# A two-block transformer on one Trainium2 core: bf16 slot map, routing choice in three pieces, results sent out by pieces, and a re-ordered attention start

## The chip, the cores and the metric

The kernel runs on one core of one Trainium2 chip. The metric is the device time of one execution in microseconds, lower is better. A profiled execution has a span, from its first to its last instruction, and a little time around it.

## The reference, cut to what matters

Sixteen sequences of 256 tokens with 128 channels pass through six sublayers, each behind a layer norm without weights. `_L0_ffn_ref` is itself an attention (16 heads of 8 channels, over all keys) followed by eight small experts; `_L0_attn_ref` is a causal attention with one shared key and value head; `_L1_ffn_ref` sends each token to its two best of eight experts; `_L1_attn_ref` is a decay scan with a gate.

```python
x = L0_attn_x                                             # 16 x 256 x 128
x = x + 0.5 * _L0_ffn_ref(_layernorm(x, axis=-1), ...)    # attention over all keys, then 8 small experts
x = x + _L0_attn_ref(_layernorm(x, axis=-1), ...)         # causal attention, rotary by head
x = x + 0.5 * _L0_ffn_ref(_layernorm(x, axis=-1), ...)
x = x + 0.5 * _L1_ffn_ref(_layernorm(x, axis=-1), ...)    # routed experts, top 2 of 8
x = x + _L1_attn_ref(_layernorm(x, axis=-1), ...)         # decay scan
x = x + 0.5 * _L1_ffn_ref(_layernorm(x, axis=-1), ...)
return x
...
def _L1_ffn_ref(x, gate_w, gate_b, ...):
    logits = jnp.einsum('bsh,he->bse', x, gate_w) + gate_b
    topv, topi = jax.lax.top_k(logits, TOPK)
    probs = jax.nn.softmax(topv, axis=-1)
    out = jnp.zeros_like(x)
    for e in range(E):
        we = jnp.sum(probs * (topi == e), axis=-1)
        out = out + we[..., None] * _expert_ffn(x, w1[e], ...)
    return out
```

## The kernel before, in words

`build` runs the stages one after the other, with a barrier of all engines between them: `setup`; `attention`, `route`, `experts_dense` (first sublayer); `attention` with `causal` set (second); `attention`, `route`, `experts_dense` (third); `route` with dispatch, `slot_map`, `experts_routed`, `combine` (fourth); `state_mix`, `state_out` (fifth); `route`, `slot_map`, `experts_routed`, `combine` again (sixth); then `dump` writes the result (L1931). Within a stage each engine has an order of its own, written out by hand, and engines wait for each other on semaphores. `m.x` holds the 4096 tokens as 32 tiles of 128.

**Attention.** One step `c` is a sequence, and it has two units `n` of eight heads. Queries and keys are split into three bf16 parts, stored to the DRAM tensor `qk_rows` (`store`, L647 and L649, six DMAs for a sequence) and read back with 48 part-channels on the partitions (`load`, L659, four DMAs: query and key for each half of the heads; partitions 0 to 47 and 64 to 111). A head's 256 tokens are 512 bytes in a row of `qk_rows`, and heads of the two halves alternate there. TensorE multiplies queries by keys by rows (`row_scores`, L729), VectorE takes the row maxima (L979, causal L975), POOL splits them (L584), TensorE turns them (`turn_max`, L754), ScalarE copies them (`copy_shift`, L906), and SP writes them into two further rows of the queries (`store_shift`, L666). Only with these can TensorE compute the scores by columns (`col_scores`, L743), whose exponential is ScalarE's (L891). Before the loop over the 32 units, `row_scores` runs ahead by LEAD = 22 heads: heads 0 to 15 are sequence 0, from head 16 on it needs the load of sequence 1; `turn_max(0)` stands ahead of head 16 and `turn_max(1)` behind head 21. SP's queue at the start is: store and load of sequences 0, 1 and 2, then `store_shift(0)` and `store_shift(1)`.

**Route.** Logits of eight groups of four tiles; VectorE picks the two best experts in four quarters (`pick`, L1228 to L1243; waits for two groups each), ScalarE takes an exponential of the gap (L1172), VectorE makes the two shares (`share`, L1249 to L1255). With dispatch it then counts tokens by expert (L1131, L1132), gives each choice a slot (L1282 to L1311), and multiplies the biases by the owners of the slot tiles on TensorE (L1149), which ScalarE copies (L1193); the last two shares stand at the end.

**Slot map.** The inverse of the slot list, as a sum of one-hot products: for eight groups of eight tiles of choices VectorE writes `at_hi` (slot tile, L1494), `at_lo` (row in it, L1497) and `picked` (token number where `at_hi` is one, L1500), all in f32; TensorE adds `at_lo` times `picked` into PSUM (L1465), where an f32 product shows as two records each of weights and matmul.

**Combine.** Eight loads of 512 KB bring the two results of every token (L1708); VectorE adds each tile, scaled by its share (L1719, 64 instructions). `dump` then sends all 2 MB out in one DMA.

The lines on which the order of an attention's start rests are these:

```python
for c in range(EARLY):
    store(c)
    load(c)
store_shift(0)
store_shift(1)
```

## Time and profile before

| | us |
|---|---|
| median of 3 runs | 1714.79 (1712.63 to 1716.02) |
| profiled execution | 1712.98 |
| its span | 1711.2 |

Busy shares of the span: TensorE matmul 79%, its weight load 57%, VectorE 68%, ScalarE 54%, POOL 41%. The mean granted clock of TensorE is 0.871 of full speed. The chain that ended last covers only the last combine, as the barriers cut it there; so each stage is read by itself, with the work of each engine in its window and the order of the instructions in time. Stages last from barrier to barrier, and what one loses or gains moves everything behind it.

### The profile page before, as it was taken

How to read it: one execution, taken by the hardware profiler on the slowest of the kernel's cores; microseconds unless marked ns; L12 is line 12 of the kernel's file. 1: busy time of each engine (PE TensorE's matmuls, PEld its weight loads, DVE VectorE, ACT ScalarE, POOL GpSimd, SP SyncE). 2: the span in 40 equal slices, each digit the busy share in tenths (PEclk: the TensorE clock that was granted, in tenths of full speed). 3: DMA queues.
4: the chain of work that ended last, by engine and by line, in shares of the span. 5: the costliest groups of instructions: out<-in, count | busy, mean ns of one | idle time of the engine just before them, and what ended most of it. 6: DMA issues, size and time to landing. Idle time of an engine off the chain costs nothing. (4 is left out here: it accounts for less than half of the span.)

```text
span 1711.2 us, 37565 instructions
## 1 busy us (share of the span) xinstructions
PE 1347.0 (79%) x12061; PEld 972.7 (57%) x12073; DVE 1164.5 (68%) x3807; ACT 925.5 (54%) x2206; POOL 697.2 (41%) x1086
## 2 busy tenths in 40 slices
PE   1698998597688885899897786799993756899990
PEld 1344444565355542444445466799993346899990
DVE  3778885745688885778886448566665778566664
ACT  0277777333388873577785233177772431277760
POOL 1244440001388763445410000177772440277770
PEclk9999999598599997799996895599997775699995
DMA  7656661000766643666640001011114001011125
GB/s 222 133 95 119 123 117 21 1 0 20 131 114 132 130 81 65 123 114 113 118 72 1 1 0 50 11 44 46 51 50 113 0 21 29 17 51 49 51 49 147
DMA packets 209637, 120.92 MB, mean 71 GB/s; under 512 B 19450, under 2 KB 203912, under 8 KB 209452
## 3 DMA queue, kind: packets, MB, share of 16 engines
q1 hardware_dynamic: 190620, 94.41, 28.0%
q0 software_dynamic: 9216, 17.85, 3.9%
q10 hardware_dynamic: 9616, 6.34, 1.3%
q8 instruction: 98, 1.61, 0.4%
q14 instruction: 87, 0.71, 0.2%
HBM read 65.12 MB, written 53.48 MB: 69 GB/s over the span
## 5 line engine op out<-in xcount | busy, mean ns | idle before, releaser
L891 ACT ACTIVATE arena<-ps 128x512 f32<-128x512 f32 (+1 forms) x768 | 399.7, 567 | 135.9 <-PE ps L743 133.8
L979 DVE TENSOR_REDUCE arena<-ps 128x2 f32<-128x512 f32 x512 | 326.3, 679 | 88.0 <-PE ps L729 64.6
L729 PE MATMUL ps<-arena 48*128 48x256 bf16 (+1 forms) x1536 | 244.7, 279 | 31.0 <-DMA arena<-qk_rows 21.4
L743 PE MATMUL ps<-arena 50*128 50x256 bf16 (+1 forms) x1536 | 226.2, 269 | 23.6 <-DMA arena<-arena 19.7
L1678 POOL DMA_INDIRECT arena<-normed,arena x144 | 144.5, 1004 | 194.1 <-SPq L1533 150.8
L767 PE MATMUL ps<-arena 128*25 128x256 f32 (+1 forms) x3072 | 193.4, 370 | 8.3 <-ACT arena L906 3.6
L729 PEld LDWEIGHTS ps<-arena 48*128 48x128 bf16 x1536 | 109.6, 97 | 153.8 <-DVE arena L979 49.5
L1688 POOL DMA_INDIRECT results<-arena x144 | 148.7, 1033 | 58.8 <-issue 38.4
L975 DVE CUSTOM_DVE_ANT_0 arena<-ps,maskb 128x128 bf16<-128x128 f32 (+1 forms) x512 | 148.1, 353 | 32.7 <-PE ps L729 32.3
L1567 PE MATMUL ps<-arena 128*128 128x128 f32 x1152 | 153.2, 277 | 0.0
L1635 DVE COPY arena<-mw 128x832 f32 x144 | 102.0, 709 | 63.7 <-issue 61.5
L1567 PEld LDWEIGHTS ps<-arena 128*128 128x128 f32 x1152 | 141.1, 193 | 0.0
L1604 ACT ACTIVATE arena<-ps,arena 128x128 f32<-128x128 f32 x288 | 89.9, 363 | 86.0 <-PE ps L1552 86.0
L1598 ACT ACTIVATE arena<-mw 128x512 f32 x144 | 90.9, 632 | 73.8 <-PEq L1442 69.4
L584 POOL TENSOR_TENSOR arena<-arena,ones 128x16 bf16<-128x16 f32 x96 | 20.9, 217 | 267.1 <-DVE arena L979 251.0
L743 PEld LDWEIGHTS ps<-arena 50*128 50x128 bf16 x1536 | 106.5, 96 | 40.9 <-DMA arena<-arena 21.1
L767 PEld LDWEIGHTS ps<-arena 128*25 128x25 f32 x3072 | 79.5, 104 | 81.8 <-issue 27.3
L592 POOL TENSOR_SCALAR_AFFINE_SELECT arena<-arena 128x256 f32<-128x256 f32 x256 | 103.1, 418 | 52.1 <-ACT arena L891 51.0
L1552 PE MATMUL ps<-arena 128*128 128x128 f32 x576 | 98.4, 295 | 14.5 <-issue 12.5
L1612 ACT ACTIVATE arena<-ps,arena 128x128 f32<-128x128 f32 x288 | 89.9, 363 | 27.1 <-PE ps L1567 26.9
L1430 DVE TENSOR_TENSOR arena<-arena,ps 128x512 f32<-128x512 f32 x64 | 42.9, 685 | 84.8 <-ACT arena L1406 84.8
L1552 PEld LDWEIGHTS ps<-arena 128*128 128x128 f32 x576 | 77.1, 195 | 24.5 <-issue 21.2
(268 smaller groups left out, 2776.5 us busy)
## 6 DMA issues: line engine op xcount, KB each, us to landing
arena<-qk_rows SPq DMA_DIRECT2D x192, 192.0 KB, 5.2
qk_rows<-arena SPq DMA_DIRECT2D x96, 192.0 KB, 2.4
qk_rows<-arena SPq DMA_DIRECT2D x96, 128.0 KB, 2.3
arena<-results SPq DMA_DIRECT2D x16, 512.0 KB, 7.3
qk_rows<-arena SPq DMA_DIRECT2D x96, 64.0 KB, 1.9
normed<-arena SPq DMA_DIRECT2D x16, 256.0 KB, 2.6
arena<-arena SPq DMA_DIRECT2D x192, 4.0 KB
arena<-normed,arena POOLq DMA_INDIRECT x144, 2.6
```

The costliest lines, as they stand in the source:

```text
L592: g.affine_select(blocks, blocks, [[0, 2], [1, P]], ALU.is_ge, 0.0, base=0, channel_multiplier=-1)\
L729: ins = t.matmul(row_bank(g)[:, rows_at[qt][0]:rows_at[qt][1]], qr[k, c % RB, pair, qt * P:(qt + 1) * P], kr[k, c % RB, pair, keys], start ...
L743: ins = t.matmul(col_bank(n, j)[:, cols_at[kt][0]:cols_at[kt][1]], kr[k, c % RB, pair, kt * P:(kt + 1) * P], qr[k, c % RB, pair, queries], ...
L767: last = t.matmul(PV[32 * j:32 * j + WIDE, T - w:T], vals[:, n // 2 % VB, 2 * kt + n % 2, j, (D + 1) * e:(D + 1) * e + WIDE], probs[:, e, ...
L891: a.activation(probs[:, j // QH, j % QH, 0:w], col_bank(n, j)[:, 0:w], ACT.Exp, scale=SCALE)\
L975: last = v.tensor_tensor_reduce(masked_rows[:, g % S_BANKS, of[0]:of[1]], row_bank(g)[:, of[0]:of[1]], m.maskb[:, T - width:T], 1.0, MASKE ...
L979: last = v.tensor_reduce(to, row_bank(g).rearrange("p (q k) -> p q k", q=2), AX.X, ALU.max)
L1552: last = tn.matmul(psX1[u % 2][:, c * P:(c + 1) * P], chunk(h, W_UP, c), zt[:, u % 2], start=True, stop=True)
L1567: last = tn.matmul(psM[w][:, c * P:(c + 1) * P], chunk(h, W_MIX, 2 * k + c), gated[:, w, k], start=(k == 0), stop=(k == 1))
L1635: v.tensor_copy(weights[:, t % HELD, W_MIX:], of[:, W_MIX:]).then_inc(s["held"], 1)
L1678: pool.indirect_dma_start(rows[:, t % RING], None, normed_rows, bass.IndirectOffsetOnAxis(ap=token[:, t:t + 1], axis=0)).then_inc(s[f"load ...
L1688: pool.indirect_dma_start(results, bass.IndirectOffsetOnAxis(ap=dest[:, t:t + 1], axis=0), out[:, t % 2], None, bounds_check=last_row, oob ...
```

## The change

It has four parts.

Attention: the order of heads within a row of `qk_rows` is changed, so that the eight heads of one half lie next to each other (a change of the rotary constant and of two rearrangements in `setup`), and a load reads 4 KB in one piece where it read eight pieces of 512 bytes. The load of sequence 0 is cut into two loads, one for each unit, of four DMAs each, with a semaphore of its own for the second. `store_shift(0)` and `store_shift(1)` leave SP's queue; ScalarE issues their DMAs behind its own copies.

Route: `pick` and `share` work in three pieces (tiles 0 to 15, 16 to 23, 24 to 31) in place of four quarters, each share behind its pick; the bias products and their copy go to the slot map.

Slot map: `at_lo`, `at_hi` and `picked` are bf16; `picked` has two columns sets, row number plus one (VectorE, `tensor_scalar`) and slot tile of the choice (ScalarE, eight activations a group); one product of 144 columns in place of 72; the loops are written out.

Combine: the second result is scaled by ScalarE and added by VectorE a piece at a time; in the last stage each of four pieces is sent out when it is added, and `dump` is gone.

```diff
-        rope[h * D:(h + 1) * D, h::H] = rot.T @ perm
+        rope[h * D:(h + 1) * D, h % 2 * (H // 2) + h // 2::H] = rot.T @ perm
...
-                for w in ("f_Wq", "f_Wk"):
-                    v.tensor_copy(m.mat(w).rearrange("p (d h) -> p d h", h=H), by_place(raw[w]))
+                for w, two in itertools.product(("f_Wq", "f_Wk"), range(2)):
+                    v.tensor_copy(places(m.mat(w))[:, :, two], by_place(raw[w])[:, :, two])
...
-                def load(c):
+                def load(c, units=None):
                     sp.wait_ge(s["stored"], (c + 1) * 16 * STORES)
                     wait_past(sp, s["col_scores"], (c - RB + 1) * 2 * OH)
+                    pairs = slice(0, 2 * PAIRS) if units is None else pairs_of(units)
+                    done = loaded[c % RB] if units in (None, 0) else s["loaded_rest"]
...
-                            of = dram["qk_rows"][c, w].rearrange("r (d g two) t -> two (r d) g t", d=D, two=2)
-                            sp.dma_start(to[half(h, ROW), c % RB], of[h]).then_inc(loaded[c % RB], 16)
+                            of = dram["qk_rows"][c, w].rearrange("r (d two g) t -> two (r d) g t", d=D, two=2)
+                            sp.dma_start(to[half(h, ROW), c % RB, pairs], of[h][:, pairs]).then_inc(done, 16)
...
-                for c in range(EARLY):
+                store(0)
+                load(0, 0)
+                load(0, 1)
+                for c in range(1, EARLY):
                     store(c)
                     load(c)
-                store_shift(0)
-                store_shift(1)
...
+                        if g == OH:
+                            pe.wait_ge(s["loaded_rest"], 16 * LOADS)
...
-                copy_shift(0)
-                copy_qk(EARLY)
-                copy_shift(1)
+                for n in range(2):
+                    copy_shift(n)
+                    act.wait_ge(s["shift_sb"], n + 1)
+                    for h in range(2):
+                        at = 64 * h + ROW
+                        act.dma_start(qr[at:at + 2, 0, pairs_of(n)].rearrange("p r t -> p (r t)"),
+                                      shift[2 * OH * h:2 * OH * h + 2 * OH, n % 2]).then_inc(shifted[n % 2], 16)
+                    if n == 0:
+                        copy_qk(EARLY)
...
-QUARTERS, QT = 4, TILES // 4
+PICKS = (slice(0, 4 * GT), slice(4 * GT, 6 * GT), slice(6 * GT, TILES))
...
                 exponential(0)
+                copy(GROUPS - 1)
                 exponential(1)
-                copy(GROUPS - 1)
                 exponential(2)
-                exponential(3)
-                if dispatch:
-                    act.wait_ge(s["biases"], 1)
-                    a.activation(r.bias.rearrange("p c t -> p (c t)"), BIAS, ACT.Copy)
...
                 pick(0)
+                share(0)
                 pick(1)
+                share(1)
                 pick(2)
-                share(0)
-                share(1)
...
+                share(2)
...
-                share(2)
-                share(3)
...
-        at_lo = take(2, AT_ONCE, P)
-        at_hi = take(2, AT_ONCE, SLOT_TILES)
-        picked = take(2, AT_ONCE, SLOT_TILES)
+        at_lo = take(2, AT_ONCE, P, dt=BF16)
+        at_hi = take(2, AT_ONCE, SLOT_TILES, dt=BF16)
+        picked = take(2, AT_ONCE, 2, SLOT_TILES, dt=BF16)
...
+                for n in range(GROUPS):
+                    act.wait_ge(s["hi"], n + 1)
+                    wait_past(act, s["used"], n - 1)
+                    for k in range(AT_ONCE):
+                        tile = n * AT_ONCE + k
+                        last = a.activation(picked[:, n % 2, k, 1], at_hi[:, n % 2, k], ACT.Copy,
+                                            scale=m.const("slot")[:, tile:tile + 1])
+                    last.then_inc(s["high"], 1)
...
-                        v.tensor_tensor(picked[:, u], at_hi[:, u], choices(dest, n, SLOT_TILES), ALU.mult)\
-                            .then_inc(s["picked"], 1)
+                    v.tensor_scalar(picked[:, u, :, 0], at_hi[:, u], row, None, ALU.mult).then_inc(s["low"], 1)
...
+                link(v.scalar_tensor_tensor(out=empty, in0=MAP[:, SLOT_TILES:2 * SLOT_TILES], scalar=float(P), in1=empty,
+                                            op0=ALU.mult, op1=ALU.add))
...
+                if out is not None:
+                    for i in range(PIECES):
+                        sp.wait_ge(s["added"], i + 1)
+                        sp.dma_start(out.rearrange("(t p) c -> p t c", p=P)[:, tiles(i), :], m.x[:, tiles(i), :])\
+                            .then_inc(s["stored"], 16)
...
+                for i in range(PIECES):
+                    act.wait_ge(s[f"loaded{i}1"], 16)
+                    for k in range(N):
+                        t = i * N + k
+                        last = nc.scalar.activation(got[:, i, 1, k], got[:, i, 1, k], ACT.Copy, scale=r.share[1][:, t:t + 1])
+                    last.then_inc(s["scaled"], 1)
...
+                    v.tensor_tensor(m.x[:, tiles(i), :], m.x[:, tiles(i), :], got[:, i, 1], ALU.add).then_inc(s["added"], 1)
...
-        dump(nc, m, dram, m.x)
+        if stages < 6:
+            dump(nc, m, dram, m.x)
```

## Rows read from the trace of the kernel before

**Rows 1.** Work of each engine by stretch: us, busy (instructions), granted clock, DMA, GB/s.

```profile
core 0: us, PE busy (x) PEld busy (x) DVE busy (x) ACT busy (x) POOL busy (x), PEclk, DMA share, GB/s
...
83.40:299.90 216.50, 194.63 (x2313) 102.67 (x2310) 163.49 (x314) 167.09 (x383) 82.13 (x152) 1.00 0.50 95
...
1068.40:1101.60 33.20, 27.55 (x128) 27.38 (x128) 22.21 (x36) 0.00 (x0) 0.00 (x0) 0.50 0.00 0
...
1679.20:1701.70 22.50, 0.00 (x0) 0.00 (x0) 17.24 (x64) 0.00 (x0) 0.00 (x0) 0.50 0.76 187
1701.70:1711.20 9.50, 0.00 (x0) 0.00 (x0) 0.00 (x0) 0.00 (x0) 0.00 (x0) 0.50 0.75 221
```

**Rows 2.** Groups of instructions by line, first slot map: busy us, mean ns | idle before.

```profile
L1465 PE MATMUL ps<-arena 128*128 128x72 f32 x128 | 27.6, 422 | 5.2 <-DVE arena L1500 5.2
...
L1497 DVE TENSOR_TENSOR arena<-cst,arena 128x1024 f32<-128x1024 f32 x8 | 9.8, 1224 | 5.1 <-PE ps L1465 5.1
L1494 DVE TENSOR_TENSOR arena<-cst,arena 128x576 f32<-128x576 f32 x8 | 6.0, 753 | 0.0
...
L1505 DVE TENSOR_SCALAR arena<-ps 128x72 f32<-128x72 f32 x1 | 0.2, 232 | 4.8 <-PE ps L1465 4.8
```

**Rows 3.** The same view, VectorE at the end of the first dispatch route.

```profile
L1304 DVE TENSOR_SCALAR arena<-arena 128x72 f32<-128x72 f32 x1 | 0.2, 199 | 0.0
...
L1286 DVE TENSOR_SCALAR arena<-arena 128x8 f32<-128x8 f32 x1 | 0.2, 172 | 0.0
```

**Rows 4.** ScalarE in time: start us, us, line, count; route, then experts.

```profile
1047.99 0.31 ACT L1172 ACTIVATE arena<-arena 128x8 f32<-128x8 f32 x2
...
1112.85 0.62 ACT L1612 ACTIVATE arena<-ps,arena 128x128 f32<-128x128 f32 x2
```

**Rows 5.** TensorE in time, start of the first attention.

```profile
61.90 1.03 PE L729 MATMUL ps<-arena 48*128 48x256 bf16 x6 [6.27 <-DMA arena<-qk_rows]
...
76.28 0.29 PE L754 MATMUL ps<-identb,arena 128*32 128x128 bf16 x1
...
82.74 0.39 PE L743 MATMUL ps<-arena 50*128 50x256 bf16 x1 [5.85 <-DMA arena<-arena]
```

**Rows 6.** SP's queue in time, the same start (DMA issues).

```profile
53.90 2.61 SPq L659 DMA_DIRECT2D arena<-qk_rows  x4
...
63.72 2.53 SPq L659 DMA_DIRECT2D arena<-qk_rows  x4
...
77.36 2.67 SPq L666 DMA_DIRECT2D arena<-arena  x4
```

**Rows 7.** ScalarE in time, the same start.

```profile
76.89 1.28 ACT L891 ACT_TABLE_LOAD   x1
83.38 1.08 ACT L891 ACTIVATE arena<-ps 128x512 f32<-128x512 f32 x2 [5.21 <-PE ps L743]
```

**Rows 8.** TensorE in time, starts of the second and third attention.

```profile
444.78 0.50 PE L729 MATMUL ps<-arena 48*128 48x128 bf16 x4 [1.13 <-DMA arena<-qk_rows]
...
455.60 0.39 PE L743 MATMUL ps<-arena 50*128 50x256 bf16 x1 [6.22 <-DMA arena<-arena]
...
698.64 0.39 PE L743 MATMUL ps<-arena 50*128 50x256 bf16 x1 [4.20 <-DMA arena<-arena]
```

**Rows 9.** DMA traffic: first load alone, later loads, stores (55.2:56.2, 57:60.6, 61.4:62.8), combine (1684:1694).

```profile
DMA packets 355, 0.18 MB, mean 179 GB/s; under 512 B 5, under 2 KB 355, under 8 KB 355
...
DMA packets 1014, 0.50 MB, mean 138 GB/s; under 512 B 46, under 2 KB 1014, under 8 KB 1014
...
DMA packets 971, 0.47 MB, mean 334 GB/s; under 512 B 58, under 2 KB 971, under 8 KB 971
...
DMA packets 5761, 2.90 MB, mean 290 GB/s; under 512 B 96, under 2 KB 5761, under 8 KB 5761
```

**Rows 10.** End of the first dispatch route in time: VectorE, then ScalarE.

```profile
1065.10 0.19 DVE L1311 CAST arena<-arena 128x72 int32<-128x72 f32 x1
...
1067.15 0.53 ACT L1193 ACTIVATE arena<-ps 128x432 f32<-128x432 f32 x1 [11.83 <-PE ps L1149]
```

**Rows 11.** VectorE in time, the last combine.

```profile
1683.35 17.67 DVE L1719 SCALAR_TENSOR_TENSOR x<-arena,x 128x128 f32<-128x128 f32 x64 [11.28 <-DMA arena<-results]
```

More of the change, by code:

```diff
@@ L1144, in _ @@
                     pe.wait_ge(s["fixed"], 2)
-                    for q in range(QUARTERS):
+                    for q in range(len(PICKS)):
                         count(q)
-                    pe.wait_ge(s["owned"], 1)
-                    for c in range(6):
-                        last = t.matmul(BIAS[:, c * SLOT_TILES:(c + 1) * SLOT_TILES], m.m_bcols[:, c, :], owner[0:E],
-                                        start=True, stop=True)
-                    last.then_inc(s["biases"], 1)
             @block.scalar
@@ L1217, in normalise @@
                     last.then_inc(s["z_dve"], 1)
-                rev = m.const("rev").unsqueeze(1).to_broadcast([P, QT, E])
                 def along(x):
-                    return x.unsqueeze(2).to_broadcast([P, QT, E])
+                    return x.unsqueeze(2).to_broadcast([P, x.shape[1], E])
                 def pick(q):
-                    at = quarter(q)
-                    dve.wait_ge(s["logits"], 2 * q + 2)
-                    link(v.tensor_tensor(r.logits[:, at], psL[q], bias.unsqueeze(1).to_broadcast([P, QT, E]), ALU.add))
+                    at = PICKS[q]
+                    wide = [P, at.stop - at.start, E]
+                    rev = m.const("rev").unsqueeze(1).to_broadcast(wide)
+                    dve.wait_ge(s["logits"], at.stop // GT)
+                    for k in range(at.start // (2 * GT), at.stop // (2 * GT)):
+                        last = v.tensor_tensor(r.logits[:, 2 * GT * k:2 * GT * (k + 1)], psL[k],
+                                               bias.unsqueeze(1).to_broadcast([P, 2 * GT, E]), ALU.add)
+                    link(last)
                     left = r.logits
@@ L1458, in _ @@
             def _(pe):
-                def part(i, u, live):
-                    n = i * 2 + u
+                t = nc.tensor
+                for c in range(6):
+                    last = t.matmul(BIAS[:, c * SLOT_TILES:(c + 1) * SLOT_TILES], m.m_bcols[:, c, :], r.owner[0:E],
+                                    start=True, stop=True)
+                last.then_inc(s["biases"], 1)
+                for n in range(GROUPS):
                     pe.wait_ge(s["lo"], n + 1)
-                    pe.wait_ge(s["picked"], n + 1)
-                    first, final = isinstance(n, int) and n == 0, isinstance(n, int) and n == GROUPS - 1
+                    pe.wait_ge(s["low"], n + 1)
+                    pe.wait_ge(s["high"], n + 1)
                     for k in range(AT_ONCE):
-                        last = nc.tensor.matmul(MAP, at_lo[:, u, k], picked[:, u, k],
-                                                start=first and k == 0, stop=final and k == AT_ONCE - 1)
+                        last = t.matmul(MAP, at_lo[:, n % 2, k], picked[:, n % 2, k].rearrange("p v t -> p (v t)"),
+                                        start=(n == 0 and k == 0), stop=(n == GROUPS - 1 and k == AT_ONCE - 1))
                     last.then_inc(s["used"], 1)
-                steps(pe, part)
+            @block.scalar
+            def _(act):
+                a = nc.scalar
+                for n in range(GROUPS):
+                    act.wait_ge(s["hi"], n + 1)
[5 more added lines that the diff above has]
+                    last.then_inc(s["high"], 1)
+                    if n == 0:
+                        act.wait_ge(s["biases"], 1)
+                        a.activation(r.bias.rearrange("p c t -> p (c t)"), BIAS, ACT.Copy)
             @block.vector
@@ L1502, in _ @@
-                loop(dve, GROUPS // 2, body)
+                for n in range(GROUPS):
+                    u = n % 2
+                    wait_past(dve, s["high"], n - 1)
+                    v.tensor_tensor(at_hi[:, u], m.const("slot").unsqueeze(1).to_broadcast([P, AT_ONCE, SLOT_TILES]),
+                                    choices(hi, n, SLOT_TILES), ALU.is_equal).then_inc(s["hi"], 1)
+                    wait_past(dve, s["used"], n - 1)
+                    v.tensor_tensor(at_lo[:, u], m.const("column").unsqueeze(1).to_broadcast([P, AT_ONCE, P]),
+                                    choices(lo, n, P), ALU.is_equal).then_inc(s["lo"], 1)
+                    dve.wait_ge(s["hi"], n + 1)
+                    v.tensor_scalar(picked[:, u, :, 0], at_hi[:, u], row, None, ALU.mult).then_inc(s["low"], 1)
@@ L1692, in _, with combine @@
                     pool.wait_ge(s[f"sent{k}"], SLOT_TILES // 2 * 16)
-def combine(nc, m, name, r, results):
+def combine(nc, m, name, r, results, out=None):
     PIECES, N = 4, TILES // 4
     with ExitStack() as ctx:
-        s = semaphores(nc, ctx, name, " ".join(f"loaded{i}{c}" for i in range(PIECES) for c in range(2)) + " added")
+        s = semaphores(nc, ctx, name, " ".join(f"loaded{i}{c}" for i in range(PIECES) for c in range(2)) +
+                       " first scaled added stored")
         take = m.layout()
@@ new lines, in _ @@
+                    dve.wait_ge(s[f"loaded{i}0"], 16)
+                    for k in range(N):
+                        t = i * N + k
+                        last = v.scalar_tensor_tensor(out=m.x[:, t, :], in0=got[:, i, 0, k], scalar=r.share[0][:, t:t + 1],
+                                                      in1=m.x[:, t, :], op0=ALU.mult, op1=ALU.add)
+                    last.then_inc(s["first"], 1)
+                    dve.wait_ge(s["first"], i + 1)
+                    dve.wait_ge(s["scaled"], i + 1)
@@ L1893, in first_attention, with second_ffn @@
               m.a_row[:, :], m.mat("a_Wo"), dram, causal=True, twice=False)
-def second_ffn(nc, m, dram, name, which):
+def second_ffn(nc, m, dram, name, which, out=None):
     r = Routing(m)
@@ L1901, in second_ffn @@
     experts_routed(nc, m, name + "_experts", r, dram["normed"], dram["results"][which])
-    combine(nc, m, name + "_combine", r, dram["results"][which])
+    combine(nc, m, name + "_combine", r, dram["results"][which], out)
 def second_attention(nc, m, name):
```

92 lines of the change are left out of this document (37 added, 55 removed).

## The prediction, made before the change was run

> **What bounds the kernel now.** The page's chain of waits ends at the last barrier, so I cut the span at the barriers and asked for each engine's work in each stretch. The part of the first attention behind its first exponential shows TensorE at work in 194.6 of 216.5 us, VectorE in 163.5 and ScalarE in 167.1 [rows 1]: TensorE is the bound, at a granted clock of 1.00, so what its start loses or gains passes to the end of the stage. The slot map lasts 33.2 us, of which TensorE has 27.6 at a granted clock of 0.50, VectorE 22.2 and ScalarE none [rows 1]: TensorE again, in 128 records for 64 products of f32, and VectorE waits 5.1 and 4.8 us for it [rows 2]. The last combine and the dump, 22.5 and 9.5 us, have DMA at three quarters of its share [rows 1]: loads first, then 2 MB out by themselves. So three of the four parts touch what bounds their stage. After the windows I read the starts of the attentions instruction by instruction, since there no engine is busy and the order decides.
>
> **Attention starts (three times).** From the first issue of the load of sequence 0 at 53.90 [rows 6] to the first product by rows at 61.90 [rows 5], which waits 6.27 us for it, are 8.0 us: 4 DMAs of 48 partitions and 4 KB each, 0.79 MB, at the 138 GB/s of the loads [rows 9] is 5.7, and 2.3 are for issue and landing. With half the load in front, the first heads start some 3 us earlier. But `turn_max(1)` stands behind heads that need the load of sequence 1, and that load is still issued at about 63.72 [rows 6]: the four more DMAs of the split cost SP 4 x 0.65 us (2.61 for four, [rows 6]) in time in which it waits for the store anyway. So the time of `turn_max(1)`, 76.28 [rows 5], moves only by what the second load gains in speed. At 138 GB/s it gains nothing, at 290 GB/s (the combine's rate, [rows 9]) 5.7 - 2.7 = 3.0, of which I keep 2.6, because SP's queue and heads 16 to 21 are behind it. I take 190 GB/s, near the 179 of the first microsecond of a load alone [rows 9], as the packet size is only one of the differences: 1.2 us per attention, 3.6 in all (0 to 7.8).
>
> The greater part comes behind `turn_max(1)`. Today ScalarE copies its result, SP's four shift DMAs take 2.67 from 77.36 [rows 6], the first product by columns waits 5.85 us for them and starts at 82.74 [rows 5], and the first exponential starts at 83.38 [rows 7], 7.1 us behind `turn_max(1)`. In that order both units' shifts land as one train. After the change the DMAs of unit 0 leave behind `turn_max(0)`, ahead of head 16, so the first products by columns no longer wait for them; what stays behind `turn_max(1)` is its 0.3 us, a copy of 0.3, two DMA issues of 0.65 on ScalarE and the table load of 1.28 [rows 7], about 3.2. That saves 3.9 in the first attention. In the second, `turn_max(1)` is 7.3 us ahead of the first exponential (product at 455.60, wait 6.22 [rows 8]), which saves 4.0; in the third 5.5 us (698.64, wait 4.20 [rows 8]), 2.2. Together 10.1, and with the loads **-13.7**, between -10 and -18. The split is hidden elsewhere: the second attention waits for its first load only 1.13 us [rows 8], so an earlier start of heads there is worth little, and I give the split nothing of its own. The issues on ScalarE stand ahead of `copy_qk` of the third sequence, whose store is not needed for another two periods; if that cover is gone, 2.6 us per attention.
>
> A page of the Trainium skill speaks against the loads' share: "DMA: Bandwidth & Descriptors", section Specifications, gives 512 bytes as the smallest transfer for line rate, so 4 KB would bring nothing. The trace agrees so far that stores and combine loads in packets of 512 bytes move 334 and 290 GB/s [rows 9]; by that rule the sum would be 3.6 us smaller.
>
> **Slot map (twice).** TensorE: the f32 product has two records of 0.21 us (27.6 / 128 [rows 2]). In bf16 it has one; whether the 144 columns then take one such record or less, a group of eight takes at most 8 x 0.21 = 1.7 us, half of the 3.45 it takes now. VectorE becomes the next bound: 9.8 for `at_lo` and 6.0 for `at_hi` stay [rows 2], since both compare a full-size f32 table with a broadcast; `picked` was another 8 x 0.75 and is now a `tensor_scalar` of 576 columns. For that I have 172 ns at 8 columns and 199 at 72 [rows 3], a slope of 0.42 ns a column, so 172 + 568 x 0.42 = 0.41 us; the upper bound is the 0.75 of the same shape as `at_hi` [rows 2]. VectorE is then busy 22.2 - 8 x 0.34 = 19.5, and 0.3 for one more operation at the tail. ScalarE adds eight activations of 72 columns a group: two took 0.31 at 8 columns and 0.62 at 128 with an operand per partition [rows 4], so one is 0.155 to 0.31, a group 1.24 to 2.5; I take 1.75. VectorE's group is 1.22 + 0.75 + 0.41 = 2.4, so ScalarE stays beside it. Behind VectorE's last group come ScalarE's or TensorE's last (1.7), and the 1.1 that VectorE's work and its two waits leave of the stretch today (33.2 - 22.2 - 9.9): 19.5 + 0.3 + 1.7 + 1.1 = 22.6, against 33.2. The six bias products and their copy of 0.53 [rows 10] now lie at the start, beside VectorE. If ScalarE takes 2.5 a group, the map is 24 to 25; if `low` is as dear as before, 25.3; if bf16 output makes VectorE's other writes cheaper, 20. So -10.7 each, **-21.4** (-16 to -26).
>
> A rule of the Trainium skill would make it better: "VectorE: DVE Perf Modes", section What auto-detection actually checks, lets a one-source operation of 16-bit data in SBUF go at four elements a cycle. No row of before shows a bf16 `tensor_scalar`; by that rule `low` would be nearer 0.2 us as an estimate, and the sum 1.6 us less per map.
>
> **Routes.** The dispatch route ends with the bias chain: ScalarE's copy starts at 1067.15, waits 11.83 us for its products and ends at 1067.68; VectorE's last cast, which the map needs, ends at 1065.29 [rows 10]. Without the chain the end moves by 2.4 at most. The wider first piece waits for four groups in place of two, and `share(0)` directly behind `pick(0)` waits for an exponential, against one pick less; I take 0.5 net of loss, so -1.9 each, **-3.8** (+2 to -6). The two routes without dispatch: one small pick's fixed costs (0.17 to 0.2 an operation [rows 3]) against the same waits, **-1.1** (+2 to -3).
>
> **Combine.** VectorE's 64 scaled additions take 17.67 us from 1683.35 after a wait of 11.28 for results [rows 11], about 0.27 each. Half of them become ScalarE's, at most 0.31 [rows 4], and four wide additions of 1024 columns at `at_lo`'s 1.22 [rows 2]. In the fourth sublayer the stage ends behind the last load instead of behind VectorE: -1.0 (0 to -2). At the end, loads and stores now share one stream: 4.19 + 2.10 = 6.29 MB at 290 GB/s [rows 9] is 21.7 us, with an estimated 2.6 for the start and the last landing (as 8.0 - 5.7 above) 24.3, against 22.5 + 9.5 = 32.0 [rows 1]: **-7.7** (at 256 GB/s, the middle of 290 and the dump's 221 [rows 1], 27.2 and -4.8; with the 2.10 MB at the stores' 334 [rows 9], 23.4 and -8.6). Together **-8.7**. Setup has three more copies on VectorE, **+0.4**.
>
> **Sum.** -13.7 - 21.4 - 3.8 - 1.1 - 8.7 + 0.4 = -48.3. The profiled execution took 1712.98, its span 1711.2 and 1.8 around it; it becomes 1664.7. The median of the runs is 1.8 above the profiled execution, so I predict 1666.
>
> **Rivals.** First, the loads are bound by something other than their packets: only 96 partitions are written, against 128 in the combine. Then 138 GB/s stays and the result is 1666 + 3.6 = 1670. (The rule of "DMA: Bandwidth & Descriptors" in the Trainium skill gives the same.) For it speaks that the same packets reach 290 and 334 elsewhere [rows 9]; chance 0.2. Second, the loads reach the 290 of the combine: 1666 - 4.2 = 1662; 0.15. Third, the slot map goes at the pace of ScalarE, 8 x 0.31 a group [rows 4], or of an undiminished `low`: 2.5 to 3 us more per map, 1672; the ScalarE row at 8 columns speaks against the first, nothing against the second; 0.2. Fourth, **slower than before**: the longer rows go to few partitions, and each DMA engine works off a 4 KB row by itself, so a load becomes slower. A sequence's period is 13.5 us of steady state (216.5 / 16 [rows 1]), and its DMA now takes 5.7 for the load and about 2.4 for the store (0.79 MB at 334 [rows 9]). It decides from a load of about 11.1 us, half of today's rate; beyond it each further microsecond costs 3 x 16 = 48, so at 12.1 us, 65 GB/s, the whole gain is gone, and at 60 GB/s (13.1) the kernel takes about 1714 + 48 = 1762. The DMA share of 0.50 in that window [rows 1] leaves a factor of two, and nothing suggests that longer packets halve the rate; 0.03. That the change does not do what it says is covered: TensorE's two records of f32 may be of the matrix rather than the type, in which case the map is still within its 33.2 and the result 1687 (0.03).
>
> **How the numbers follow.** The forecast has 0.39, the rivals 0.2, 0.15, 0.2, 0.03 and 0.03. The range takes in the first three rivals and the bounds of the terms, of which the attentions' (-10 to -18) and the maps' (-16 to -26) are the widest: 1649 to 1685. A change within 0.2%, 3.4 us, about what a measurement of this kernel can tell from none, needs nearly every gain to fail: 0.02; slower 0.03 by the fourth rival and a little for what I do not see, 0.04 in all; faster 0.94.
>
> **What would show it.** Right: the first exponential some 3 us behind `turn_max(1)`; the windows behind it as long as before; slot map 22 to 23 us with VectorE the busiest engine and no wait of VectorE for TensorE before the tail; the last combine near 24 us with DMA busy throughout. Wrong: a product by columns or by rows that waits for DMA in the steady state; `picked` waiting on ScalarE in every group; in the route, VectorE waiting for ScalarE's exponential longer than a pick; the loads' packets of 4 KB at the old 138 GB/s.

## The result, and the profile of the changed kernel

| | before | after |
|---|---|---|
| median of the runs, us | 1713.71 (1710.87 to 1716.02) | 1653.85 (1652.04 to 1655.28) |
| span of the profiled execution, us | 1711.2 | 1650.3 |

The ratio is 0.965, with a 95% interval of 0.9636 to 0.9663: 59.9 us less, where 48 were forecast. Cut at the barriers, the profiled executions show where it went (us):

| stages | before | after | difference | forecast |
|---|---|---|---|---|
| three attentions | 262.1, 243.9, 259.8 | 254.6, 233.2, 253.5 | -24.5 | -13.7 |
| two slot maps | 33.2, 33.0 | 21.6, 21.6 | -23.0 | -21.4 |
| two dispatch routes | 42.2, 42.2 | 40.2, 40.2 | -4.0 | -3.8 |
| two routes without dispatch | 33.9, 33.9 | 33.5, 33.5 | -0.9 | -1.1 |
| combine of the fourth sublayer | 22.5 | 21.85 | -0.7 | -1.0 |
| last combine with the dump | 32.0 | 24.7 | -7.2 | -7.7 |
| two routed experts (not changed) | 206.1, 202.6 | 203.1, 205.3 | -0.3 | 0 |

The last line says how far one stage of one execution can be trusted: the routed experts, the same code in every kernel here, took between 202.6 and 207.1.

The stretches behind the first exponential, the slot map, and the last combine, as [rows 1] had them (us, busy time and count of each engine, granted clock, DMA share, GB/s):

```profile
76.66:292.26 215.60, 192.50 (x2304) 102.10 (x2304) 163.58 (x314) 167.07 (x383) 82.18 (x152) 0.98 0.43 98
440.75:636.34 195.59, 172.08 (x2304) 98.69 (x2304) 161.76 (x1029) 154.87 (x407) 146.11 (x361) 0.97 0.47 108
674.44:889.80 215.36, 192.24 (x2304) 101.92 (x2304) 163.81 (x315) 167.07 (x383) 82.20 (x152) 0.98 0.42 98
1040.73:1062.34 21.61, 11.75 (x76) 9.46 (x76) 18.68 (x36) 16.62 (x65) 0.00 (x0) 0.50 0.00 0
1625.52:1650.25 24.73, 0.00 (x0) 0.00 (x0) 13.39 (x36) 9.78 (x32) 0.00 (x0) 0.50 0.98 255
```

The first attention's steady part is 0.9 us shorter than in [rows 1] (216.5), so nearly all of its gain is at the start. In the slot map VectorE has taken TensorE's place as the busiest engine, with ScalarE close behind; in the last combine DMA works all the time.

The start of the first attention: TensorE, SP's loads, ScalarE, in time (start, us, engine, line, operation, count, idle before and what ended it). L742 is the product by rows, L767 `turn_max`, L756 the product by columns, L669 the load, L938 ScalarE's shift DMAs, L904 the exponential.

```profile
57.92 0.61 PE L742 MATMUL ps<-arena 48*128 48x256 bf16 x6 [2.49 <-DMA arena<-qk_rows]
...
66.96 0.29 PE L767 MATMUL ps<-identb,arena 128*32 128x128 bf16 x1
68.62 0.61 PE L742 MATMUL ps<-arena 48*128 48x256 bf16 x4 [1.37 <-DMA arena<-qk_rows]
...
73.09 0.29 PE L767 MATMUL ps<-identb,arena 128*32 128x128 bf16 x1
...
73.32 0.39 PE L756 MATMUL ps<-arena 50*128 50x256 bf16 x1
...
77.20 0.39 PE L742 MATMUL ps<-arena 48*128 48x256 bf16 x1 [1.68 <-DVE arena L998]
```

```profile
53.78 3.59 SPq L669 DMA_DIRECT2D arena<-qk_rows  x8
...
62.00 1.71 SPq L669 DMA_DIRECT2D arena<-qk_rows  x4
...
70.78 1.72 SPq L669 DMA_DIRECT2D arena<-qk_rows  x4
```

```profile
73.72 1.28 ACTq L938 DMA_DIRECT2D arena<-arena  x2
75.37 1.28 ACT L904 ACT_TABLE_LOAD   x1 [1.68 <-issue]
76.66 1.08 ACT L904 ACTIVATE arena<-ps 128x512 f32<-128x512 f32 x2
```

The first product by rows came at 57.92 in place of 61.90 and `turn_max(1)` at 73.09 in place of 76.28 [rows 5]; the first product by columns stands right behind it, without the 5.85 us of waiting, and the first exponential came at 76.66 in place of 83.38 [rows 7]. Four load DMAs now take SP 1.71 us, where they took 2.61 and 2.53 [rows 6].

The slot map by lines, as [rows 2] (busy us, mean ns, idle before): L1516 is `at_lo`, L1513 `at_hi`, L1519 the low part of `picked`, L1485 the high part, L1473 the product.

```profile
L1485 ACT ACTIVATE arena<-arena,cst 128x72 bf16<-128x72 bf16 x64 | 16.3, 341 | 12.6 <-DVE arena L1513 12.5
L1516 DVE TENSOR_TENSOR arena<-cst,arena 128x1024 bf16<-128x1024 f32 x8 | 9.8, 1222 | 0.0
L1473 PE MATMUL ps<-arena 128*128 128x144 bf16 x64 | 8.9, 320 | 7.9 <-ACT arena L1485 7.9
...
L1513 DVE TENSOR_TENSOR arena<-cst,arena 128x576 bf16<-128x576 f32 x8 | 6.0, 756 | 0.0
L1519 DVE TENSOR_SCALAR arena<-arena 128x576 bf16<-128x576 bf16 x8 | 3.0, 369 | 0.0
```

TensorE needs 8.9 us for 64 products of 144 columns, where the 128 records of f32 took 27.6 [rows 2]. VectorE no longer waits in the loop. TensorE waits about 1 us a group for ScalarE's half of `picked` (7.9 in all), which costs the loop nothing, as VectorE sets its pace.

### The profile page after: what moved, and what is told of

Read it like the earlier page. It is cut to its first block and busy times, and to the rows that moved or that the text cites. A ratio compares the mean times of both kernels' runs of the same rounds, so it can differ in the third digit from the quotient of the medians.

```text
span 1650.3 us, 37270 instructions
## 1 busy us (share of the span) xinstructions
PE 1309.3 (79%) x11925; PEld 927.2 (56%) x11937; DVE 1140.1 (69%) x3684; ACT 977.4 (59%) x2394; POOL 697.2 (42%) x1086
## 3 DMA queue, kind: packets, MB, share of 16 engines
q1 hardware_dynamic: 126708, 94.36, 24.1%
## 5 line engine op out<-in xcount | busy, mean ns | idle before, releaser
L904 ACT ACTIVATE arena<-ps 128x512 f32<-128x512 f32 (+1 forms) x768 | 399.8, 567 | 116.9 <-PE ps L756 115.0
L742 PE MATMUL ps<-arena 48*128 48x256 bf16 (+1 forms) x1536 | 241.9, 278 | 27.5 <-DMA arena<-qk_rows 12.6
L756 PE MATMUL ps<-arena 50*128 50x256 bf16 (+1 forms) x1536 | 226.8, 268 | 4.1 <-ACT arena L904 3.6
L742 PEld LDWEIGHTS ps<-arena 48*128 48x128 bf16 x1536 | 107.9, 97 | 150.8 <-DVE arena L998 53.7
L994 DVE CUSTOM_DVE_ANT_0 arena<-ps,maskb 128x128 bf16<-128x128 f32 (+1 forms) x512 | 148.0, 353 | 22.8 <-PE ps L742 22.7
L756 PEld LDWEIGHTS ps<-arena 50*128 50x128 bf16 x1536 | 105.8, 95 | 19.9 <-ACT arena L904 10.5
```

The source lines that it names most:

```text
L742: ins = t.matmul(row_bank(g)[:, rows_at[qt][0]:rows_at[qt][1]], qr[k, c % RB, pair, qt * P:(qt + 1) * P], kr[k, c % RB, pair, keys], start ...
L756: ins = t.matmul(col_bank(n, j)[:, cols_at[kt][0]:cols_at[kt][1]], kr[k, c % RB, pair, kt * P:(kt + 1) * P], qr[k, c % RB, pair, queries], ...
L904: a.activation(probs[:, j // QH, j % QH, 0:w], col_bank(n, j)[:, 0:w], ACT.Exp, scale=SCALE)\
L994: last = v.tensor_tensor_reduce(masked_rows[:, g % S_BANKS, of[0]:of[1]], row_bank(g)[:, of[0]:of[1]], m.maskb[:, T - width:T], 1.0, MASKE ...
```

## The experiments

### The attention: which of three edits gained what

Four kernels have the edits of the attention in other combinations: the kernel before with the 4 KB pieces alone (b_layout) or with ScalarE's shifts alone (b_shift), and the changed kernel with the first load whole (u_split) or with the 512-byte pieces (u_layout).

```diff
 b_layout: before, with
-    of = dram["qk_rows"][c, w].rearrange("r (d g two) t -> two (r d) g t", d=D, two=2)
+    of = dram["qk_rows"][c, w].rearrange("r (d two g) t -> two (r d) g t", d=D, two=2)
 (and the order of heads in setup); u_layout: after, with the reverse
 b_shift: before, with
-    store_shift(0)
-    store_shift(1)
 (and the DMAs behind copy_shift on ScalarE, as in the change)
 u_split: after, with
-    load(0, 0)
-    load(0, 1)
+    load(0)
```

> The kernel before, with the order of heads in qk_rows and the loads in 4 KB pieces alone; order of the start, first load whole and shifts on SP stay. Theory by the prediction's terms: the loads give 1.2 us per attention (0 to 2.6), the shift order is untouched, so the three attentions take 765.9 - 3.6 = 762 and the kernel about 1710 against 1713.7. Theory of interaction: the shifts' DMAs of the kernel before stand in SP's queue behind the third load, both its issue and its transfer; if 4 KB pieces shorten that load and its issues, the shifts land almost as early as ScalarE's would, so this part alone gives nearly all of what the attentions gained (24.6 us), 742 to 745, and the kernel takes about 1690 to 1693.

> The kernel before, with the first two shifts issued by ScalarE behind its copies alone; loads of 512-byte pieces. Prediction's terms: 10.1 us (3.9, 4.0, 2.2), the kernel takes about 1703.6; turn_max(1) stays where it was (38.5, 37.5, 38.5 us behind the barrier) and the first exponential comes 3.2 behind it. Theory of interaction: the same for this kernel, as the third load is slow here. A rival: the DMAs of ScalarE's queue share the engines with the third load and land late, gain below 5 us.

> The changed kernel with the load of sequence 0 whole again (four DMAs, no second semaphore). By the prediction the split gives nothing: 1654, within 1.5 us, attentions 741 to 743. Rival: the split is what moved turn_max(1) by 3.0 to 3.7 us in each attention: 1663, attentions 750.

> The changed kernel with 512-byte pieces again (order of heads, copies of setup and loads as before; split and ScalarE's shifts stay). Prediction's terms: 3.6 us slower, 1657.5. Theory that the pieces carry the gain beyond the forecast: turn_max(1) goes back by 3.0 to 3.7 us in each attention and the waits for shifts in the second attention's steady part come back (3 to 4 us): 12 to 14 us slower, 1666 to 1668.

| kernel | 4 KB | shifts on ScalarE | split | attentions, us | median, us |
|---|---|---|---|---|---|
| before | | | | 765.8 | 1713.7 |
| b_layout | x | | | 752.6 | 1698.6 |
| b_shift | | x | | 753.7 | 1700.4 |
| u_layout | | x | x | 751.7 | 1661.0 |
| u_split | x | x | | 746.4 | 1658.5 |
| after | x | x | x | 741.3 | 1653.9 |

(The upper two rows of the four have the old map and combine, the lower two the new.) Five other kernels below have the attention of after, and took 741.3 to 744.3 for it: differences under 3 us between single rows mean little. Alone, the pieces gave 13.2 us and the shifts 12.2; together 19.5, not 25.4. The theory of interaction was half right: the parts overlap, but the pieces alone were far from nearly everything (752.6, not 742 to 745). The split, costed at nothing, is worth 2 to 5 us: by the medians 1658.5 against 1653.85. u_layout lies between its two theories, 7.1 us slower by the median and 10.4 by its attentions.

The timelines tell why. TensorE in u_split and, below it, in u_layout, first attention (L737 and L735 are the product by rows, L762 and L760 `turn_max`):

```profile
60.94 1.03 PE L737 MATMUL ps<-arena 48*128 48x256 bf16 x6 [5.83 <-DMA arena<-qk_rows]
...
70.19 0.29 PE L762 MATMUL ps<-identb,arena 128*32 128x128 bf16 x1
70.41 1.04 PE L737 MATMUL ps<-arena 48*128 48x256 bf16 x4
...
75.32 0.29 PE L762 MATMUL ps<-identb,arena 128*32 128x128 bf16 x1
```

```profile
58.25 1.03 PE L735 MATMUL ps<-arena 48*128 48x256 bf16 x6 [2.66 <-DMA arena<-qk_rows]
...
70.33 0.61 PE L735 MATMUL ps<-arena 48*128 48x256 bf16 x4 [2.53 <-DMA arena<-qk_rows]
...
74.80 0.29 PE L760 MATMUL ps<-identb,arena 128*32 128x128 bf16 x1
```

In u_split the third line shown, heads 16 and 17, which need the load of sequence 1, has no wait for it: `turn_max(1)` is 14.4 us behind the first product, which is the pace of 22 heads. The same 14.4 us lie between 61.90 and 76.28 in the kernel before [rows 5]. In u_layout the first product comes early, but the second load is slow, and TensorE waits 2.53 us for it. So two chains lead to `turn_max(1)`: the first load and 22 heads, and the second load. In the kernel before they are equally long: the trace has the last DMA of the second load landing at 71.47, and `turn_max(0)`, which stands ahead of head 16, ends at 71.44. In u_split that DMA lands at 69.12, 1.3 us before TensorE comes to head 16.

Behind the barrier, `turn_max(1)` starts in the three attentions at (us)

| before | b_shift | u_split | u_layout | after |
|---|---|---|---|---|
| 38.5, 37.5, 38.5 | 38.6, 37.3, 38.1 | 37.1, 35.1, 36.9 | 37.1, 36.3, 37.5 | 35.4, 34.4, 34.9 |

The shifts hardly move it. Beside them, either edit of the loads alone does (5.4 us over the three with the pieces, 3.7 with the split), and both move it by 9.8, about the sum. Each shortens both chains: in u_layout, for example, the first product comes 3.6 us sooner behind the barrier than before, and the second load has landed 1.2 us sooner.

For the shifts, b_layout shows that the parts overlap. Its SP queue and TensorE (L667 load, L674 `store_shift`, L751 product by columns):

```profile
72.05 1.72 SPq L667 DMA_DIRECT2D arena<-qk_rows  x4
73.81 3.10 SPq L674 DMA_DIRECT2D arena<-arena  x4
```

```profile
78.84 0.39 PE L751 MATMUL ps<-arena 50*128 50x256 bf16 x1 [3.20 <-DMA arena<-arena]
```

The third load is issued 2.7 us earlier than in the kernel before (the shifts at 73.81, not 77.36 [rows 6]), and the wait for the shifts falls from 5.85 to 3.20 with no edit of the shifts.

### The slot map: what VectorE and ScalarE can do

```diff
 m_bf16in: after, with
-    lo, hi = take(2 * TILES), take(2 * TILES)
+    lo, hi = take(2 * TILES, dt=BF16), take(2 * TILES, dt=BF16)
 (and bf16 copies of the tables "column" and "slot")
 m_pool: after, with
-    a.activation(picked[:, n % 2, k, 1], at_hi[:, n % 2, k], ACT.Copy, scale=...)     # eight a group
+    nc.gpsimd.tensor_tensor(picked[:, n % 2, :, 1], at_hi[:, n % 2], choices(m.const("slot"), n, SLOT_TILES), ALU.mult)
 x_map: after, with
-    v.tensor_tensor(at_lo[:, u], ...)
+    v.tensor_scalar(at_lo[:, u, k], column, lo[:, n * AT_ONCE + k:n * AT_ONCE + k + 1], None, ALU.is_equal)   # eight a group
```

> The changed kernel with the two tables and the two lists that VectorE compares in the slot map in bf16 as well (two copies more at its start). By the prediction's step the comparisons are paid by columns, whatever the type: 1.22 and 0.75 us stay, the map goes from 21.6 to 21.9, the kernel stays at 1654. Rival: with both sources in two bytes they go at twice the rate; then VectorE needs 1.3 us a group and ScalarE's 2.04 is the next bound, the map takes 20.5 to 21.3 and VectorE shows waits for ScalarE.

> The changed kernel with ScalarE's eight activations a group replaced by one multiplication of 576 columns on POOL. If VectorE with 2.08 us a group is the bound of the map (the prediction's step), it stays near 2.08 and only the tail is shorter: 20.3 to 21.0 against 21.6. Rival: ScalarE's 2.04 holds VectorE back, and the map falls below 19.5. A second rival: POOL needs more than 2.1 us for 576 columns or slows VectorE, and the map takes more than 22.

> The changed kernel with at_lo written by eight tensor_scalar operations of 128 columns with a scalar per partition, from a bf16 table, in place of one operation of 1024. Theory: one-source operations of bf16 take about 0.1 us each in a row, 0.8 in place of 1.15 a group; VectorE then needs 1.75 a group, ScalarE's 2.04 becomes the bound, and the map takes 21.0 to 21.5 against 21.6. Rival: with a scalar operand they take 0.17 to 0.2 each, and the map takes 23 or more.

The maps took 21.85 us in m_bf16in, 28.0 in m_pool and 22.9 in x_map, against 21.6 (medians 1654.6, 1666.3, 1654.4). Lines of the first map in m_bf16in, m_pool and x_map:

```profile
L1519 DVE TENSOR_TENSOR arena<-arena 128x1024 bf16<-128x1024 bf16 x8 | 9.8, 1224 | 0.0
...
L1516 DVE TENSOR_TENSOR arena<-arena 128x576 bf16<-128x576 bf16 x8 | 6.1, 757 | 0.0
```

```profile
L1487 POOL TENSOR_TENSOR arena<-arena,cst 128x576 bf16<-128x576 bf16 x8 | 16.5, 2061 | 47.7 <-DVE arena L1511 47.7
L1517 DVE TENSOR_SCALAR arena<-arena 128x576 bf16<-128x576 bf16 x8 | 10.0, 1252 | 0.0
L1514 DVE TENSOR_TENSOR arena<-cst,arena 128x1024 bf16<-128x1024 f32 x8 | 9.7, 1214 | 0.0
```

```profile
L1519 DVE TENSOR_SCALAR arena<-arena 128x128 bf16<-128x128 bf16 x64 | 11.2, 260 | 0.0
```

A comparison with one source spread over the columns costs 1.22 us for 1024, with both sources in f32 or both in bf16: the step that paid it by columns holds. The Trainium skill, "VectorE: DVE Perf Modes", section What auto-detection actually checks, asks for 16-bit tensors with a step of one for the faster form; a spread source has none, and the trace agrees. m_pool does not answer whether VectorE or ScalarE held the map, as it met the second rival: POOL took 2.06 us a group, and VectorE's `tensor_scalar`, 0.37 us before, took 1.25. One group in time:

```profile
1051.66 1.22 DVE L1514 TENSOR_TENSOR arena<-cst,arena 128x1024 bf16<-128x1024 f32 x1
1051.82 2.06 POOL L1487 TENSOR_TENSOR arena<-arena,cst 128x576 bf16<-128x576 bf16 x1 [0.92 <-DVE arena L1511]
1052.80 1.25 DVE L1517 TENSOR_SCALAR arena<-arena 128x576 bf16<-128x576 bf16 x1
```

The `at_lo` that began ahead of POOL keeps its time; `low` begins during POOL's operation and ends 0.17 us behind it (1054.05, 1053.88). The Trainium skill, "SBUF — State Buffer", section Who interferes with whom, has such one-source operations and POOL exclude each other, the later one waiting; these rows agree. In x_map eight small operations take the place of one of 1.22 and cost 11.2 us busy in 64 (1.4 a group), so that run's rival (0.17 to 0.2 each) was nearer, though the map, with 22.9, stayed just under the 23 that it named. VectorE shows no wait in the loop of the changed kernel, so it sets its pace; ScalarE's 2.04 a group is so close behind that relieving VectorE alone could not have brought much, which no run here measured.

### The end, and the bias chain of the routes

```diff
 c_dump: after, with
-    second_ffn(nc, m, dram, "g2", 1, dram["out"])
+    second_ffn(nc, m, dram, "g2", 1)     # and dump(...) at the end
 r_bias: after, with the six products by r.owner and the copy to r.bias back at the end of route
```

> The changed kernel with the result sent out in one DMA behind the last combine, as before; the scaling on ScalarE stays. The prediction's working: ScalarE's share is worth 0.7 (the fourth sublayer's combine went from 22.5 to 21.85), so the last combine takes 21.9 and the dump 9.5, 6.6 us more than the 24.73 now: 1660.5. Rival: the scaling on ScalarE is what shortens the end, and the pieces only share one stream of 255 GB/s: 2 to 3 us slower, 1656.5.

> The changed kernel with the bias products and their copy back at the end of the dispatch routes; picks in three pieces and shares beside them stay. Prediction's step: this chain ended a route 2.4 us behind VectorE's last operation, and the pieces themselves cost about 0.5; so each dispatch route goes from 40.2 to 42.6, the map stays at 21.6, the kernel takes 1658.6. Rival: the three pieces are what gained, and the chain was hidden by the barrier: routes at 40.2 to 41.0, 1654 to 1655.5.

c_dump: last combine 21.5, dump 9.5, together 30.9 against 24.7; 1660.2, 6.3 slower. The sending by pieces is worth 6.3, the scaling on ScalarE the rest. In the changed kernel the loads go at about 290 GB/s and the last stores at about 348 (4.5 to 19.5 us behind the start of the stage; DMA share, then GB/s in 40 slices):

```profile
DMA  9999999999999999999999999999999999999999
GB/s 289 291 288 295 291 288 285 295 291 288 288 294 288 291 291 288 290 292 292 289 287 291 294 291 285 290 294 287 295 289 290 333 345 348 339 348 350 348 348 348
```

r_bias: dispatch routes 42.6 each, 2.4 more, and 1659.1, 5.2 slower; its last copy on ScalarE waits for its products as in [rows 10]:

```profile
1042.73 0.53 ACT L1208 ACTIVATE arena<-ps 128x432 f32<-128x432 f32 x1 [11.87 <-PE ps L1165]
```

42.6 against the 42.2 of before also prices the three pieces: 0.4 of loss, taken as 0.5.

### Is the first exponential on the path?

```diff
 x_exp: after, with, early in each attention and route,
+    a.activation(spare, m.const("ident")[:, 0:1], ACT.Exp)
 x_best: x_exp, with
-    load(0, 1)
     store(1)
+    load(0, 1)
     load(1)
     store(2)
     load(2)
+    store_shift(1)      # and no longer on ScalarE; whole_split(3) behind two more maxima on VectorE
 x_all: x_best with the at_lo of x_map
```

> The changed kernel with one exponential of a column more on ScalarE, early in each attention and each route where ScalarE is idle, so that the table load of 1.28 us is no longer between turn_max(1) and the first exponential, nor between a pick and its share. If both lie on the path: routes 1.2 us shorter each (VectorE's wait for the exponential in front of share(0)), attentions up to 1.3 each, 8.7 us in all, 1645. Rival: in the attention TensorE waits for row maxima directly behind its first products by columns (1.7 us), so an earlier exponential gains nothing there: 4.9 us from the routes alone, 1649.

> x_exp and x_map together, and in the attention: the second shift back on SP's queue, behind the third load; the store of sequence 1 ahead of the second half of the first load; VectorE's splitting of the fourth sequence two row maxima later. If the start is set by the second load and by what ScalarE does behind turn_max(1): turn_max(1) 1.4 us earlier, the first exponential another 2.6, so 3 to 4 us per attention against the changed kernel, and 4.9 from the routes: 1638 to 1641. Rival: the pace of row maxima (0.62 us a head on VectorE) sets the start: 1 us per attention, 1646.

> The changed kernel with the early exponentials and the re-ordered attention start (second shift on SP, store of sequence 1 ahead of the second half of the first load, splitting of the fourth sequence two maxima later); slot map as in the changed kernel. If the parts add up: routes 5.4 us, attentions about 2 us less than the changed kernel's 741, map 21.6: 1642 to 1646. Rival: the attentions' share is not there (the pace of row maxima sets the start): 1647 to 1648, as with the early exponentials alone.

| | after | x_exp | x_all | x_best |
|---|---|---|---|---|
| four routes, us | 147.4 | 141.9 | 141.9 | 141.9 |
| three attentions | 741.3 | 743.3 | 739.0 | 739.4 |
| median | 1653.85 | 1647.7 | 1644.3 | 1644.9 |
| ratio to before | 0.965 | 0.9614 | 0.9607 | 0.9604 (0.9590 to 0.9617) |

The routes gained 5.5 us, 1.3 to 1.4 each, as VectorE's wait for the exponential went. In the changed kernel it stands ahead of `share(0)`; x_exp has no such wait:

```profile
1022.53 0.17 DVE L1258 TENSOR_SCALAR arena<-arena 128x16 f32<-128x16 f32 x1 [1.22 <-ACT arena L1182]
```

The attentions gained nothing from it, though their first exponential came 1.3, 1.3 and 0.5 us earlier. TensorE in x_exp (L743 product by rows, L768 `turn_max`):

```profile
73.73 0.29 PE L768 MATMUL ps<-identb,arena 128*32 128x128 bf16 x1
...
77.83 0.39 PE L743 MATMUL ps<-arena 48*128 48x256 bf16 x1 [1.68 <-DVE arena L1000]
```

4.1 us behind `turn_max(1)` TensorE waits 1.68 us for VectorE's row maxima, just as in the changed kernel (77.20): VectorE is splitting the fourth sequence there, and takes the next row maxima only behind it. In the changed kernel:

```profile
74.21 0.42 DVE L978 CAST arena<-arena 128x512 bf16<-128x512 f32 x1
...
76.46 2.48 DVE L998 TENSOR_REDUCE arena<-ps 128x2 f32<-128x512 f32 x4
```

In x_best the wait is 0.76 us and the first exponential another 1.2 to 2.1 us earlier than in x_exp. Of these 1.9 to 3.4 us per attention the three stages show some 2 in all against the changed kernel, no more than like rows differ by, and the second attention has all of it (231.2 against 233.2). So x_all's 3 to 4 us per attention failed. In the first attention of x_best, `turn_max(1)` has not moved (35.5 us behind the barrier, against 35.4), as the second half of the first load came too late (TensorE in x_best, this wait and the 0.76):

```profile
64.28 0.61 PE L745 MATMUL ps<-arena 48*128 48x256 bf16 x4 [1.55 <-DMA arena<-qk_rows]
...
79.03 0.39 PE L745 MATMUL ps<-arena 48*128 48x256 bf16 x1 [0.76 <-DVE arena L1003]
```

Against the changed kernel x_best and x_all are 9 to 10 us faster; between themselves, and from x_exp (0.9614, its interval 0.9600 to 0.9628), they can't be told apart.

## Why the prediction was right, and where its steps were not

The time lay in the range and the sign was sure, since three of the four parts touched the bound of their stage. That the range held was in part luck: the attention left its own bounds, and the lower end of the range had room for it only because the other terms came out near their middle. By steps:

**Slot map**: right, 1 us short each. TensorE's records halved as said, VectorE took over, and ScalarE stayed beside it at 16.3 / 8 = 2.04 a group (1.75 taken, 1.24 to 2.5 as bounds). `low` took 0.37 (0.41 taken); in a row the operations overlap, and VectorE's busy time is 18.7, not 19.8. The other estimate for `low`, 0.2, was too low. From 128 columns (0.26 in x_map) to 576 (0.37) a column costs 0.24 ns, as an estimate from these two rows, where the comparisons of 576 and 1024 columns (0.756 and 1.222) give 1.04; by the same line 0.23 us of `low` do not hang on the columns.

**Routes**: -4.0 and -0.9 for -3.8 and -1.1, and r_bias confirms both terms of it, 2.4 and 0.4.

**Combine**: -0.7 and -7.2 for -1.0 and -7.7. The loads went at the 290 GB/s of the trace; c_dump shows that the gain is the common stream. The 2.6 us for the start and the last landing were said to be 8.0 - 5.7, which is 2.3: by that the stage would have been 24.0 and the term -8.0.

**Attention**: -24.5, outside of the bounds of -10 to -18. Over the three attentions, the time up to `turn_max(1)` fell by 9.8 us where 3.6 were forecast; from there to the first exponential it fell by 9.8 (from 7.1, 7.3 and 5.5 to 3.6, 3.2 and 3.2) where 10.1 were; and behind the first exponential it fell by 5.0 where nothing was. So the working of the shifts held by its interval, and three other steps of this term failed.

First, "the time of `turn_max(1)` moves only by what the second load gains in speed". It moved by 3.1 us in the first attention, not 1.2, and the split was not worth nothing. The trace of the kernel before had the row to look at, TensorE at the first head of sequence 1:

```profile
71.15 0.29 PE L754 MATMUL ps<-identb,arena 128*32 128x128 bf16 x1
71.51 0.90 PE L729 MATMUL ps<-arena 48*128 48x256 bf16 x4
```

No wait stands there: the heads came from the first load at their own pace, and the second load, landing at 71.47, was only just not late. I had taken the dependency in the code for the only bound without looking for the wait, and so had not priced the other chain, which the split shortens.

The 1.2 us for the second load's speed came out as a number: from its first issue to its first use it took 6.6 us (62.00 to 68.62) in place of 7.8 (63.72 to 71.51). But by the trace about half of that is SP's shorter issue (the last DMA goes out 1.3 us behind the first, not 1.9) and half the transfer (that DMA lands 5.3 us later, not 5.8), where I had put all of it down to the rate, so the number was partly luck.

Second, "still issued at about 63.72". The second load left at 62.00 and the third at 70.78, not 74.79. SP issues the second load when the store of sequence 1 has landed. The last DMA of that store, before and after:

```profile
59.46 0.45 SPq L649 DMA_DIRECT2D qk_rows<-arena  x1
```

```profile
60.22 0.46 SPq L657 DMA_DIRECT2D qk_rows<-arena  x1
```

It goes out later in the changed kernel, as eight load issues ahead of it take 3.59 us and four took 2.61. Yet SP waits only 1.3 us behind it, where it waited 3.8, because the store lands sooner. The first load, ahead of it in the same queue, is also done sooner: 22.3 us behind the barrier, not 24.1. b_shift and u_layout, whose attentions differ in the split alone, show the same (first load done at 24.2 and 22.7, store landed at 26.0 and 24.7); why a store lands so soon behind the load no run here separates. I had taken the end of this wait as fixed. I had also priced issues by [rows 6] as if their cost did not hang on the pieces: four of 4 KB pieces cost SP 1.71 us. The page has all loads (KB each, median us from issue to landing; before, then after, where the two halves count as loads of 96 KB of their own):

```profile
arena<-qk_rows SPq DMA_DIRECT2D x192, 192.0 KB, 5.2
```

```profile
arena<-qk_rows SPq DMA_DIRECT2D x180, 192.0 KB, 4.4
```

The rule of the Trainium skill's "DMA: Bandwidth & Descriptors", section Specifications, by which 4 KB pieces would bring nothing over 512 bytes, does not hold for this load: from issue to landing it took 4.4 us for 5.2, and u_layout is 7.1 us slower than after.

Third, late shifts in the second attention's steady part were left at nothing. The waits of the product by columns for a shift, before and after (us in total, times, longest):

```profile
PE ps L743 <- DMA arena<-arena: 3.4, 5, 1.2
```

```profile
PEld ps L756 <- DMA arena<-arena: 0.4, 2, 0.2
```

They are gone, and this part of the stage is 3.6 us shorter (195.6 for 199.2 from the first exponential to the barrier). b_layout has 196.2 there, b_shift 198.2: it is the shorter loads on SP's queue, ahead of the shifts, that did it.

The 10.1 us of the shifts were right as an edit of the kernel before (b_shift: 12.2), with `turn_max(1)` where it was, as said. As edits, the shifts and the loads do not add up, since the pieces already shorten the queue in which the shifts waited: behind b_layout the shifts are worth 752.6 - 746.4 = 6.2. In all, this term came out 10.8 us short.

The rivals: that the loads gain nothing, and that they reach 290 GB/s, both fall (6.6 us from first issue to first use, where the first would leave 7.8 and the second 4.8); so does the slot map at ScalarE's or the old `low`'s pace. DMA in the attention's steady part fell from a share of 0.50 to 0.43, far from the slower rival's point. Of the signs of being right that were named in advance, the windows behind the first exponential did not stay as long as before and the map fell below its 22 to 23 us; the others came.

## What to carry to other kernels

Before a transfer is called the bound, look for the wait at the instruction that needs it, and for when the transfer landed; where no wait stands there, another chain leads to the same instruction, and both have to be priced. A transfer that is issued when another has landed moves with whatever makes that one land sooner. Work moved off a queue and a faster queue are in part the same gain twice: price the second with the first already in place. An engine whose start comes earlier gains only what the next engine behind it can follow, so read on past the first exponential to the next wait.

## What was not expected of the hardware

The issue of four load DMAs took SP 2.61 us with 512-byte pieces and 1.71 with 4 KB pieces of the same bytes. One POOL operation of 576 columns beside VectorE took 2.06 us and VectorE's one-source bf16 operation, begun behind it, took 1.25 in place of 0.37; the two-source one begun ahead of it kept its 1.21.
